# Products of ones ahead of the first chunk, and four orders of VectorE and GpSimd changed

## What was changed

Ahead of chunk 0, fifteen transposes of the identity become nine products of a 128 by 384 tile of ones, which VectorE fills first of all; the wait for the identity moves behind them. The remainder of the value columns of chunk 7 goes from VectorE to GpSimd. VectorE splits the last part of the context (chunks 6 and 7) before it completes the inverse deviation of rows 0 to 127, not after. The four maxima that ride in the query product of group 1 stand behind its steps 2, 4, 6 and 7 instead of 1, 3, 5 and 7. In the expert product, the weight split of a step stands behind the split of that step's result on ScalarE and VectorE, not ahead of it.

```diff
--- before.py
+++ after.py
@@ -71,12 +71,12 @@
 HELD = {"o": 5, "down": 4}
 PRING = 6
 LO_EARLY = 3
-WARM = 15
+WARM = 9
 FILL = {"value_hi": 5, "value_lo": 4, "chunk_1": 5}
 TRING = 4
 TANH_AT = ("o", 6)
 
-LO_DVE = [*range(U_KV, U_KV + KC), UNITS - 1]
+LO_DVE = [*range(U_KV, U_KV + KC - 1), UNITS - 1]
 
 POOL_TILES = (SLOTS - 2) * 2 * TT
 
@@ -136,7 +136,7 @@
 STEPS = steps_main()
 
 RIDERS = {("vB", 0): {4: ("ln1T", 1, 0), 6: ("ln1T", 1, 1)}, ("q", 0, 2): {2 * n + 1: ("max", 0, n // 2, n % 2) for n in range(4)},
-          ("q", 1, 0): {2 * n + 1: ("max", 0, 2 + n // 2, n % 2) for n in range(4)}, ("q", 1, 1): {2: ("maxT", 0)}}
+          ("q", 1, 0): {min(2 * n + 2, KC - 1): ("max", 0, 2 + n // 2, n % 2) for n in range(4)}, ("q", 1, 1): {2: ("maxT", 0)}}
 
 
 def reader_steps():
@@ -364,6 +364,7 @@
         w_hi = place("w_hi", [P, RING, DIM], F32R, region(RING * 4 * K))
         w_lo = place("w_lo", [P, RING, DIM], F32R, region(RING * 4 * K))
         ident = place("ident", [P, P], F32, region(4 * P))
+        warm = place("warm", [P, KW], F32R, region(4 * KW))
         gate_st = place("gate_st", [P, KC, EXPERTS], F32, region(4 * KC * EXPERTS))
         gate_by_expert = place("gate_by_expert", [P, EXPERTS, KC], F32, region(4 * KC * EXPERTS))
         gate_dram = nc.dram_tensor("gate_dram", (EXPERTS, P, KC), F32).ap()
@@ -397,8 +398,8 @@
             sem(n) for n in ("g_loaded", "tanh_ready", "gate_turned", "gate_stored"))
         gate_fetched = [sem(f"gate_fetched{n}") for n in range(2)]
         gate_loaded = [sem(f"gate_loaded{e}") for e in range(EXPERTS)]
-        ident_zeroed, ident_ready, ones_ready, key_ones_ready = (
-            sem(n) for n in ("ident_zeroed", "ident_ready", "ones_ready", "key_ones_ready"))
+        warm_ready, ident_zeroed, ident_ready, ones_ready, key_ones_ready = (
+            sem(n) for n in ("warm_ready", "ident_zeroed", "ident_ready", "ones_ready", "key_ones_ready"))
         eps_ready, var_ready, lnvar_done, rstd_guess, rstd_ready, shift_ready = (
             sem(n) for n in ("eps_ready", "var_ready", "lnvar_done", "rstd_guess", "rstd_ready", "shift_ready"))
         half_var_ready, newt_ready = sem("half_var_ready"), sem("newt_ready")
@@ -684,7 +685,7 @@
 
             for s in READ_STEPS:
                 kind = s[0]
-                for u in SPLITS.get(s, ()) if kind != "up" else ():
+                for u in SPLITS.get(s, ()) if kind not in ("up", "exp") else ():
                     split_w(u)
                 if s == TANH_AT:
 
@@ -769,6 +770,8 @@
                 elif kind == "exp":
                     b = when_full(act, s)
                     copy(moe_hi[:, s[1], :], bank[b][:, 0:SEQ]).then_inc(moe_hi_done, 1)
+                    for u in SPLITS.get(s, ()):
+                        split_w(u)
                 elif kind == "downL" and s[2] == 1:
                     guess_rstd(s[1])
 
@@ -793,6 +796,9 @@
             for u in range(U_KV + 2, U_Q):
                 pool.wait_ge(key_cols_hi, u)
                 lo(kvw_lo[:, u, 0:KW], stage_of(u)[:, 0:KW], kvw_hi[:, u, 0:KW]).then_inc(key_cols_lo, 1)
+            u = U_Q - 1
+            pool.wait_ge(w_hi_done, u + 1)
+            lo(kvw_lo[:, u, KW:KVW], stage_of(u)[:, KW:KVW], kvw_hi[:, u, KW:KVW]).then_inc(w_ready, 1)
 
             nc.gpsimd.memset(v_hi[:, :, :, :, HD:P].rearrange("p c t g d -> p (c t g) d").bitcast(F32),
                              1.0).then_inc(ones_ready, 1)
@@ -946,6 +952,7 @@
                     v_.tensor_scalar(lat_rows[:, tt, :], lat_rows[:, tt, :], r_sum[:, tt:tt + 1], None,
                                      ALU.mult).then_inc(lat_scaled, 1)
 
+            v_.memset(warm[:, :].bitcast(F32), 1.0).then_inc(warm_ready, 1)
             v_.memset(eps[:, :], EPS).then_inc(eps_ready, 1)
             v_.memset(k_hi[HD:AUG].rearrange("p g c s -> p (g c s)").bitcast(F32), 1.0).then_inc(key_ones_ready, 1)
             link(v_.memset(row_max[:, :], 0.0))
@@ -970,12 +977,11 @@
                 statistics(tt, op)
                 if tt == 0:
                     split_w(5)
+                    split_c(4)
                 else:
-                    split_w(7)
                     x_split(("ln1T", 0, 0), x1_hi)
                 inverse(tt)
                 if tt == 0:
-                    split_c(4)
                     split_w(6)
                 else:
                     x_split(("ln1T", 0, 1), x1_hi)
@@ -990,7 +996,7 @@
 
             for s in VECTOR_STEPS:
                 kind = s[0]
-                for u in SPLITS.get(s, ()):
+                for u in SPLITS.get(s, ()) if kind != "exp" else ():
                     split_w(u)
                 if kind in ("kB", "vB"):
                     kv_split(s, 1)
@@ -1244,8 +1252,10 @@
                         elif (tt, h) == (TT - 1, 1):
                             op.then_inc(w_used, 1)
 
+            pe.wait_ge(warm_ready, 1)
+            for _ in range(WARM):
+                mm(bank[NBANK - 1][:, 0:KW], warm[:, 0:P], warm[:, :], start=True, stop=True)
             pe.wait_ge(ident_ready, 1)
-            keep_busy(NBANK - 1, WARM)
             for s in STEPS:
                 kind, u = s[0], unit_of(s)
                 if kind == "kvA":
```

## What the kernel has to compute

```python
hidden = concatenate([context, layernorm(x)], axis=1)      # 256 + 256 rows of 1024
q = layernorm(x) @ Wq.T;  k = hidden @ Wk.T;  v = hidden @ Wv.T   # 16 heads, 4 of k and v, 96 wide
attn = softmax(q @ k.T / sqrt(96))
x = x + tanh(g_x) * ((attn @ v) @ Wo.T)
n = layernorm(x)
shared = relu(n @ up) ** 2 @ down
routed = ((n @ fc1) @ expert) * sum(top2(n @ gate)) @ fc2
out = x + tanh(g_f) * (layernorm(shared + routed) * gamma + beta)
```

## Where the time went without the edit

| what | value |
|---|---|
| time, median of 3 runs | 295.95 us |
| the profiled execution's own time | 296.3 us |
| its span on the slowest core (core 1) | 294.5 us |
| spans of the eight cores | 291.9, 294.5, 293.3, 292.8, 293.2, 292.4, 293.0, 292.4 us |
| granted clock, mean of a core | 0.994 to 0.998 |
| PE (TensorE) busy | 283.4 us, 96% of the span |
| DVE (VectorE), ACT (ScalarE), POOL (GpSimd) busy | 62%, 59%, 68% |
| all recorded waits of PE, core 1 | 4.3 us, all in the first 24 us |
| chain that ended last | PE 82%, POOL 4%, DMA 4%, DVE 3%, ACT 2% |

### Profiler output for the unedited kernel

The page is one execution under the profiler, slowest core; times in us unless marked ns, Lnnn a source line. Parts: engine busy times, 40 slices in busy tenths (PEclk is TensorE's granted clock), DMA queues, the critical chain, the costliest instruction groups (busy, mean ns, idle before and its releaser), DMA issues.

```text
span 294.5 us, 4307 instructions; the slowest of 8 cores (291.9 to 294.5 us)
## 1 busy us (share of the span) xinstructions
PE 283.4 (96%) x1541; PEld 243.8 (83%) x1541; DVE 181.5 (62%) x346; ACT 173.5 (59%) x288; POOL 200.9 (68%) x111
## 2 busy tenths in 40 slices
PE   7979999999999999999999999999999999999991
PEld 7968999988988988777888878888888888888880
DVE  4668465774584985877462650556765499931565
ACT  4447584467768769897693562556565944436300
POOL 0223075769788799984879406688998999999311
PEclk9999999999999999999999999999999999999998
DMA  6996026540240140343254897379786576766003
GB/s 155 293 320 236 3 68 156 200 126 28 73 142 11 65 142 12 135 151 134 71 177 131 251 334 259 127 187 282 220 250 205 157 218 214 221 204 212 0 21 122
DMA packets 15708, 46.48 MB, mean 158 GB/s; under 512 B 3015, under 2 KB 4295, under 8 KB 15687
## 3 DMA queue, kind: packets, MB, share of 16 engines
q1 hardware_dynamic: 15687, 46.21, 50.5%
HBM read 45.12 MB, written 1.08 MB: 157 GB/s over the span
## 4 chain that ended last, share of the span: by engine, by line
PE 82%; POOL 4%; DMA 4%; DVE 3%; SPq 2%; ACT 2%; issue 1%; DVEq 0%
PE bank L1165 15%; PE bank L1167 15%; PE bank L1166 15%; PE bank L1171 12%; PE bank L1172 6%; DMA kv_st<-in_w_kv 4%; PE bank L1204 2%; PE bank L1395 2%; PE bank L1409 2%; PE bank L1396 2%; PE bank L1397 2%; PE bank L1410 2%; PE bank L1411 2%; POOL p_lo L779 2%; POOL w_lo L779 2%; PE bank L1193 1%
## 5 line engine op out<-in xcount | busy, mean ns | idle before, releaser
L779 POOL TENSOR_TENSOR w_lo<-w_st,w_hi 128x1024 fp32r<-128x1024 f32 x55 | 132.7, 2425 | 50.0 <-ACT w_hi L579 49.9
L579 ACT ACTIVATE w_hi<-w_st 128x1024 fp32r<-128x1024 f32 x56 | 58.5, 1053 | 19.3 <-PE bank L1167 12.1
L1171 PE MATMUL bank<-x_parts,w_hi 128*128 128x512 f32 x128 | 45.3, 399 | 0.0
L1172 PE MATMUL bank<-x_parts,w_lo 128*128 128x256 f32 x128 | 35.9, 281 | 0.0
L779 POOL TENSOR_TENSOR p_lo<-t,p_hi 128x512 fp32r<-128x512 f32 x24 | 30.6, 1289 | 4.3 <-ACT p_hi L717 4.2
L1171 PEld LDWEIGHTS bank<-x_parts,w_hi 128*128 128x128 f32 x128 | 24.1, 188 | 6.0
L1165 PE MATMUL bank<-x_parts,w_hi 128*128 128x256 f32 x96 | 27.3, 285 | 0.0
L1166 PE MATMUL bank<-x_parts,w_hi 128*128 128x256 f32 x96 | 27.1, 282 | 0.0
L1167 PE MATMUL bank<-x_parts,w_lo 128*128 128x256 f32 x96 | 27.1, 282 | 0.0
L1010 DVE TENSOR_REDUCE row_max<-bank 128x1 f32<-128x512 f32 x32 | 21.6, 689 | 8.6 <-PE bank L1204 8.1
L1098 DVE TENSOR_REDUCE t<-bank 128x256 f32<-128x512 f32 x16 | 11.1, 692 | 22.7 <-PE bank L1172 22.6
(11 more groups left out here) (190 smaller groups left out, 709.6 us busy)
## 6 DMA issues: line engine op xcount, KB each, us to landing
w_st<-in_w_down SPq DMA_DIRECT2D x20, 512.0 KB, 4.7
w_st<-in_w_up SPq DMA_DIRECT2D x16, 512.0 KB, 5.1
w_st<-in_w_q SPq DMA_DIRECT2D x12, 512.0 KB, 4.3
w_st<-in_w_o SPq DMA_DIRECT2D x12, 512.0 KB, 3.7
gate_bc<-gate_dram SPq DMA_DIRECT2D x8, 512.0 KB, 7.6
w_st<-in_w_fc SPq DMA_DIRECT2D x4, 512.0 KB, 4.2
kv_st<-in_w_kv SPq DMA_DIRECT2D x4, 384.0 KB, 12.3
w_st<-in_w_kv SPq DMA_DIRECT2D x3, 384.0 KB, 7.6
```

The costliest lines, as they stand in the source:

```text
L579: copy = lambda o, i_: nc.scalar.activation(o, i_, ACT.Copy)
L779: return nc.gpsimd.tensor_tensor(out_, x32, hi.bitcast(F32), ALU.subtract)
L1171: mm(bank_.rearrange("p (a s) -> p a s", a=2), w, parts, start=first, stop=False)
L1172: return mm(bank_[:, 0:SEQ], wl, parts[:, 0, :], start=False, stop=final)
```

## Forecast, written ahead of the run

TensorE, 96% busy, was taken to bound the kernel. On the slowest core 0.2 (front orders) + 0.15 (maxima) + 0.1 (expert product), about 0.5 us, gave 295.45 us, with a range of 294.8 to 296.1.

## Measured

The changed kernel took 294.69 us, the median of seven runs (294.19 to 295.45), against 295.69 us of the kernel before in seven runs (295.56 to 296.02).

What follows compares the result with a forecast made beforehand.

Steps and rivals of the forecast that it cites:

- The front orders: Around 22 us: the cast ahead of the inverse removes chunk 6's 0.6 us wait; 0.1 to 0.3 us is left, summed as 0.2.
- the price of the later rows: Normalised rows come about 1.6 us later, done at about 25.6 us, when TensorE wants them at 25.0.
- The moved maxima: First maximum, at 56.81 us, stands 0.19 us behind its preceding matmul, usually 0.12; successor also late: about 0.15 us to gain.
- The expert product: The changed order in the expert product was claimed to be worth about 0.1 us.
- The products of ones: Ahead of chunk 0: it may start 0.1 to 0.2 us sooner than 4.64, lost on the slowest core in later weight waits.
- The strongest way to the other side: Later rows and GpSimd's 1 us remainder hold slowest core's chunk 7 beyond chunk 6's gain: 296.2 us; slower by over 0.2%: 0.10.

## Review

### Why the prediction was wrong

The forecast was 295.45 us, 0.5 us less than before; the change brought 1.0 us (295.69 to 294.69). The direction was right, the sum was half of what was measured, and one effect that decides the outcome was not in it.

*The main cause of the gain.* The four changed orders take waits out of TensorE's stream. With all four, without any product of ones and with VectorE's stream one memset longer, the mean span of the eight cores fell by 0.96 us (292.81 to 291.85), and the kernel took 0.998 of before (0.9965 to 0.9996), beside 0.9965 (0.9954 to 0.9975) for the whole change. The two late orders alone (the moved maxima, and the weight split behind the result in the expert product) brought 0.60 of it (293.61 to 293.01), so that about 0.4 us is left for the two front orders. Without that memset the same four orders gained nothing: 1.0012 of before (0.9997 to 1.0028).

*The front orders (the context's last split ahead of the inverse, chunk 7's values on GpSimd): forecast 0.2 us, measured about 0.4.* The step that failed was the price of the later rows: that the normalised rows come about 1.6 us later and are done at 25.6 us, when TensorE wants them at 25.0, so that most of the 0.6 us wait ahead of chunk 6 is given back. By these two figures nothing of the 0.6 us would have been left; the 0.1 to 0.3 us had no working. The figures were read from one core, on which the weights of chunks 5 and 6 had come 1.7 us apart (ScalarE's splits at 19.74 and 21.45), so that VectorE reached the cast only when ScalarE was ready to normalise. On the slowest core after the change they came 2.8 us apart; the cast ran at 20.28, while ScalarE waited for chunk 6, and the rows were complete at 23.66, ahead of the 24.01 at which TensorE took them. Where they did come 1.7 us apart with the new order, on one core with all four orders and a memset for the ones, ScalarE waited 1.94 us for VectorE and the rows were complete at 25.27, but TensorE lost only 0.34 us, because its transposes start on the first half of the rows. In the profiles of eight cores each, TensorE waited for VectorE's data in chunks 6 and 7 on 18 of 24 cores without these orders, 0.41 us a core on the average, and on none of 32 with them and a mean clock of 0.99 or more. On 11 of those 32 it waited instead at the first product with the normalised x, 0.11 to 0.89 us, 0.15 us a core: VectorE's remainder stands there behind the statistics of rows 128 to 255, which on the core with the 0.89 us waited 2.39 us for their DMA. The time from ScalarE's split of chunk 6's keys to that product was 7.03, 6.66 and 6.59 us without these orders and 6.02, 6.22, 6.52 and 6.36 with them. The forecast knew that the other cores would gain nearly all of their 0.45 to 0.95 us, and set that aside because they were not the slowest. But which core is slowest changes from run to run, so a wait that most cores have counts.

*The moved maxima: forecast 0.15 us, measured 0.16.* Right: from the first maximum to the first score product 10.55 us fell to 10.39.

*The expert product: forecast 0.1 us, measured 0.21.* The mechanism was right, the size was not: TensorE's step into the next product was 0.34 us where 0.12 is usual. With these two orders alone the kernel took 0.9976 of before (0.9963 to 0.999), and the mean span fell by 0.60 us, of which the two gaps explain 0.37. The rest is open; it is as large as the whole forecast for the two.

*The products of ones: forecast to be lost.* No run shows a gain of their own: alone they took 1.0007 of before (0.9992 to 1.0021), though chunk 0 began at 4.37 us instead of 4.64 on the cores whose data was there. That run also has the pause of VectorE that comes with its longer stream, 0.17 us in the last stretch, so a gain of that size would be hidden in it. What the forecast left out is that their memset is an instruction of VectorE. The front orders leave VectorE two instructions fewer (444 in the trace instead of 446), and at 444 an 8 KB packet of instructions runs while the output is being stored: one output piece then lands behind it, and from TensorE's last product to the end it takes 7.6 to 7.8 us instead of 6.6. The memset makes it 445 and the packet comes ahead of the output. That it is the count, and not the ones, was shown by adding a memset of two columns in their place: 7.6 and 7.8 became 6.7 and 6.6. So the ones bring no time of their own that the runs can show, but without their memset, or the one put in its place, the 1.0 us was lost. That the packet holds VectorE's last code is concluded from this, not recorded.

*The strongest way to the other side*, the late rows and GpSimd's 1 us holding chunk 7 on the slowest core, did not occur: after the change TensorE had no wait in chunk 7 there, and GpSimd's remainders for chunk 7 ended at 26.15 us.

### What to carry to other kernels

Price a reorder by the wait that most cores have, not by the one core that was slowest in one profile, and ask whether the moved work falls into time in which its engine waits anyhow. Ask too how much of a tile the next engine needs to begin: here it was half. When parts of a change do not add up, compare the last microseconds too: the place of the instruction packets among the output's packets, and the number of instructions of each engine. A gap of 0.1 to 0.2 us between two products that a list of waits does not show is found in the steps from start to start; closing two of them, 0.37 us together, shortened the mean span by 0.60 us.

### What the runs showed of the hardware

The place of the last 8 KB packet of instructions moves with the length of VectorE's stream. At 444 instructions of VectorE it ran 1.7 to 2.1 us ahead of the end and the last stretch was 1.0 us longer; at 445 and 446 it cost nothing that shows; at 447, in both kernels that had it, VectorE stood for 0.45 to 0.47 us ahead of the output, where 0.10 is usual, and the last stretch was 0.2 to 0.3 us longer. The Trainium skill, page "Runtime: NRT & Kernel Launch", section "Instruction fetch mechanics", says that an engine's sequencer fetches the next page by its own DMA queue while it executes the current one, and that crossing a block is "mostly hidden". The traces agree with it in the middle of this kernel: on the slowest core before, eight 8 KB packets run between 36 and 233 us, and TensorE has no recorded wait after 24 us. At the end of the kernel the measurement differs, with 1.0 us.

The nine products of 384 columns ahead of chunk 0 took 0.34 us from start to start, where products of 384 columns at 6.9 us took 0.18, and the first three of 256 columns 0.20, where later ones took 0.12: the start runs at about half the rate, the lower of the clock's two levels (1.2 and 2.4 GHz). The views print a granted clock of 1.00 for this time, but the trace's first record of the clock, at full, begins only at 4.5 us on this core, and from 4.61 us on the steps are the short ones. TensorE had been busy with these products since 1.32 us. On the slowest core before, the record begins at 5.3 us and the short steps at 5.36. The time varies by core: 5.1 to 7.3 us in the profile before, 4.4 to 6.2 after. Over all profiles the mean was 5.5 us on 32 cores with the ones and 6.0 us on 56 without (standard errors 0.18 and 0.15), so an earlier rise of the clock may be part of what the ones do; no time here shows what it is worth.
